# Sorted rows of a mixture of experts copied to a fixed place, as the stationary side of gate and up

## What was changed

For each pair DVE copies the two steps' 128 rows (high and low part, both 128-value chunks of a row) out of `xd`, from a row given by a register, to a fixed buffer `xw`. Gate and up are then one product for each step: the rows stand stationary at a fixed address, and the 256 columns of gate and up of the expert move past them, addressed by a register. That makes 12 matmuls of 256 columns a pair. Their result has rows on the partitions, so `h` (gate by up) is turned by PE with two fp32 transposes a pair, into a bank of its own, from which ACT and DVE make the high and low parts for the down product, which stays as it was. The gather ring goes from 6 buffers to 4, and the turned results share two banks with the turned rows. PE reads 16 expert numbers every 8 pairs (before: 8 numbers and 8 rows every 4 pairs); DVE now reads 16 row numbers every 8 pairs. `STEPS` is still 64.

```diff
-W = 128
-STEPS = 64
+W = P
+STEPS = 2 * ceil((ROWS + E * (W - 1)) // W / 2)
...
-AHEAD = 6
+AHEAD = 4
...
+        xw = [oh[:, :, :, :].rearrange("p t k e -> p (t k e)").rearrange("p (a n) -> p a n", a=2 * DC),
+              logit_work[:, AHEAD * D:6 * D].bitcast(F16).rearrange("p (a n) -> p a n", a=2 * DC)]
...
-        GU, DN, XT, YT = (4, 5), (6, 7), (2, 3), (0, 1)
+        GU, DN, XT, YT, HT = (4, 5), (6, 7), (2, 3), (2, 3), (0, 1)
         LAST_SLOT = UNITS + 4
+
+        def halves_of(u):
+
+            if u < SHARED:
+                return [gu[:, u % 2, half * 2 * P:(half + 1) * 2 * P].rearrange("p (i n) -> p i n", i=2) for half in range(2)]
+            steps = gu[:, u % 2, :].rearrange("p (i h n) -> p i h n", i=2, h=2)
+            return [steps[:, :, half, :] for half in range(2)]
...
-            def gate_up_mm(u, experts, rows):
-
+            def weights_of(expert, at, n):
+
+                cols = slice(expert * WE + at, expert * WE + at + n) if isinstance(expert, int) else bass.ds(expert + at, n)
+                return [w[:, cols] for w in (w_hi, w_lo)]
+
+            def shared_gate_up_mm(u):
+
+                pe.wait_ge(xsl_ready, u + 1)
                 if u >= 2:
                     pe.wait_ge(clipped, u - 1)
-                n = 2 * cols_of(u) // len(experts)
+                toks = slice(u * 2 * P, (u + 1) * 2 * P)
+                rows = [[xs[:, part * DC + c, toks] for part in range(2)] for c in range(DC)]
                 for half in range(2):
-                    for i, expert in enumerate(experts):
-                        dst = bank[GU[u % 2]][:, (half * len(experts) + i) * n:(half * len(experts) + i + 1) * n]
-                        mm = three(dst, [weights_of(expert, 2 * c + half) for c in range(DC)], rows[i])
+                    mm = three(bank[GU[u % 2]][:, half * 2 * P:(half + 1) * 2 * P],
+                               [weights_of(E, (2 * c + half) * P, P) for c in range(DC)], rows)
                 mm.then_inc(gu_done, 1)
+
+            def gate_up_mm(u, experts):
+
+                pe.wait_ge(staged, u - SHARED + 1)
+                pe.wait_ge(clipped, u - 1)
+                for i, expert in enumerate(experts):
+                    rows = slice(i * W, (i + 1) * W)
+                    mm = three(bank[GU[u % 2]][:, i * 2 * P:(i + 1) * 2 * P],
+                               [[xw[u % 2][:, part * DC + c, rows] for part in range(2)] for c in range(DC)],
+                               [weights_of(expert, c * 2 * P, 2 * P) for c in range(DC)])
+                mm.then_inc(gu_done, 1)
+
+            def turn_h(u):
+                pe.wait_ge(hh_ready, u + 1)
+                if u >= SHARED + 2:
+                    pe.wait_ge(ht_ready, u - 1)
+                for i in range(2):
+                    mm = pe.transpose(bank[HT[u % 2]][:, i * P:(i + 1) * P], hh[:, u % 2, i * P:(i + 1) * P], ident)
+                mm.then_inc(hturned, 1)
...
             for s in range(LAST_SLOT):
                 pair = s - SHARED
...
                 if 0 <= pair < PAIRS and pair % BLOCK == 0:
                     step_values(pair)
                 if s < SHARED:
-                    pe.wait_ge(xsl_ready, s + 1)
-                    toks = slice(s * 2 * P, (s + 1) * 2 * P)
-                    gate_up_mm(s, [E], [[[xs[:, part * DC + c, toks] for part in range(2)] for c in range(DC)]])
+                    shared_gate_up_mm(s)
                 elif s < UNITS:
-                    pe.wait_ge(xt_ready, twos_needed(pair))
-                    if pair == 0:
-                        pe.wait_ge(pad_ready, 1)
-                    gate_up_mm(s, rows_of[pair][0],
-                               [[[xd[:, part * DC + c, bass.ds(r, W)] for part in range(2)] for c in range(DC)]
-                                for r in rows_of[pair][1]])
+                    gate_up_mm(s, experts_of[pair])
                 for b in turned_back_in(s):
                     turn_back(b, s)
                 for b in turned_in(s):
                     turn_rows(b)
+                if SHARED <= s - 1 < UNITS:
+                    turn_h(s - 1)
                 if 0 <= s - 2 < UNITS:
-                    down_mm(s - 2, rows_of[s - 2 - SHARED][0] if s - 2 >= SHARED else None)
+                    down_mm(s - 2, experts_of[s - 2 - SHARED] if s - 2 >= SHARED else None)
...
+            def stage(u):
+
+                pair = u - SHARED
+                if pair == 0:
+                    dve.wait_ge(te_loaded, 2)
+                    dve.wait_ge(pad_ready, 1)
+                if pair % 8 == 0:
+                    _, values = nc.values_load_multi_w_load_instructions(
+                        r_row[0:1, 2 * pair:2 * (pair + 8)], engines=[mybir.EngineType.DVE], min_val=0, max_val=ROWS,
+                        skip_runtime_bounds_check_because="the rows were bounded where they were counted")
+                    for i in range(16):
+                        first_rows[2 * pair + i] = values[i]
+                dve.wait_ge(xt_ready, twos_needed(pair))
+                if u >= SHARED + 2:
+                    dve.wait_ge(gu_done, u - 1)
+                for i in range(2):
+                    ins = dve.tensor_copy(xw[u % 2][:, :, i * W:(i + 1) * W], xd[:, :, bass.ds(first_rows[2 * pair + i], W)])
+                ins.then_inc(staged, 1)
...
             def low_h_of(u):
                 dve.wait_ge(hth_ready, u + 1)
-                n = 2 * cols_of(u)
-                dve.tensor_tensor(hTs[:, u % 3, 1, 0:n], hh[:, u % 2, 0:n], hTs[:, u % 3, 0, 0:n],
-                                  ALU.subtract).then_inc(ht_ready, 1)
+                dve.tensor_tensor(hTs[:, u % 3, 1, :], hh[:, u % 2, :] if u < SHARED else bank[HT[u % 2]][:, 0:2 * P],
+                                  hTs[:, u % 3, 0, :], ALU.subtract).then_inc(ht_ready, 1)
...
                 for b in turned_in(s - 1):
                     low_rows(b)
+                if SHARED <= s + 1 < UNITS:
+                    stage(s + 1)
                 if 1 <= s <= UNITS:
...
             def high_h_of(u):
                 if u >= 3:
                     act.wait_ge(dn_done, u - 2)
-                act.wait_ge(hh_ready, u + 1)
-                n = 2 * cols_of(u)
-                act.activation(hTs[:, u % 3, 0, 0:n], hh[:, u % 2, 0:n], ACT.Copy).then_inc(hth_ready, 1)
+                if u < SHARED:
+                    act.wait_ge(hh_ready, u + 1)
+                    source = hh[:, u % 2, :]
+                else:
+                    act.wait_ge(hturned, u - SHARED + 1)
+                    source = bank[HT[u % 2]][:, 0:2 * P]
+                act.activation(hTs[:, u % 3, 0, :], source, ACT.Copy).then_inc(hth_ready, 1)
...
                     step_values(done)
                 for b in turned_in(s - 1):
                     high_rows(b)
+                if 1 <= s <= UNITS:
+                    high_h_of(s - 1)
                 if s < UNITS:
                     silu(s)
                 if 0 <= done < PAIRS:
...
                         take_back(b)
                 if 0 <= done < PAIRS:
                     put(s - 3, 1, rows_of[done][1])
-                if s < UNITS:
-                    high_h_of(s)
```

More of the change, by code:

```diff
@@ L33 @@
 UNITS = SHARED + PAIRS
-DIV_UP, DIV_SHIFT = 1, 7
+DIV_SHIFT = 7
 FAR = 1.0e30
@@ L271, in attn_moe_program @@
         xt_ready = sem("xt_ready")
+        staged = sem("staged")
         gu_done = sem("gu_done")
@@ L277, in attn_moe_program @@
         ht_ready = sem("ht_ready")
+        hturned = sem("hturned")
         dn_done = sem("dn_done")
@@ L341, in turned_back_in @@
             return range(twos_final(pair - 1), twos_final(pair)) if 0 <= pair < PAIRS else range(0)
-        def cols_of(unit):
-            return P if unit < SHARED else W
-        GU, DN, XT, YT = (4, 5), (6, 7), (2, 3), (0, 1)
+        GU, DN, XT, YT, HT = (4, 5), (6, 7), (2, 3), (2, 3), (0, 1)
         LAST_SLOT = UNITS + 4
+        def halves_of(u):
[3 more added lines that the diff above has]
+            return [steps[:, :, half, :] for half in range(2)]
         def turn(t):
@@ L595, in down_mm @@
                         mm = three(bank[DN[u % 2]][:, i * D:(i + 1) * D], [[hTs[:, u % 3, part, i * P:(i + 1) * P] for part in range(2)]],
-                                   [[w[:, E * WE + 4 * P:E * WE + 6 * P] for w in (w_hi, w_lo)]])
+                                   [weights_of(E, 4 * P, 2 * P)])
                 else:
@@ L604, in down_mm @@
                             at = (i * DC + c) * W
-                            mm = three(bank[DN[u % 2]][:, at:at + W], [weights_of(expert, 4 + c)],
+                            mm = three(bank[DN[u % 2]][:, at:at + W], [weights_of(expert, (4 + c) * P, P)],
                                        [[hTs[:, u % 3, part, i * W:(i + 1) * W] for part in range(2)]])
@@ L665, in _ @@
             pe.wait_ge(r_dve, 6)
-            rows_of = {}
-            BLOCK = 4
+            experts_of = {}
+            BLOCK = 8
             def step_values(pair):
```

(35 more changed lines are left out.)

## What the kernel has to compute

```python
logits = flat @ router_w.T
scores = jnp.sqrt(jax.nn.softplus(logits))
_, idx = jax.lax.top_k(scores + expert_bias, K)          # K = 4
topv = jnp.take_along_axis(scores, idx, axis=1)
...
def _clamped_swiglu(x, wg, wu, wd):
    g = jnp.clip(x @ wg.T, -ALPHA, ALPHA)                # wg, wu: 128 x 256
    u = jnp.clip(x @ wu.T, -ALPHA, ALPHA)
    return jax.nn.silu(g) * u @ wd.T                     # wd: 256 x 128
...
acc + p[:, None] * _clamped_swiglu(flat, wg, wu, wd)     # over 32 experts, then the shared one
```

## The kernel as it stood

| what | value |
|---|---|
| PE busy | 224.7 us (70%), 1808 matmuls |
| PE weight loads (PEld) | 167.9 us |
| DVE busy | 186.7 us (58%) |
| ACT busy | 138.5 us (43%) |
| POOL busy | 67.4 us (21%) |
| mean granted TensorE clock | 0.823 of full |
| share of the chain that ended last | PE 48%, DVE 25%, DMA 12%, issue 6%, ACT 5% |
| largest line in that chain | PE L447 (the matmuls of `three`), 34% |

### Profiler output for the unedited kernel

How to read it: one execution, slowest core, us unless ns; L and a number is a source line. 1 busy time by engine, 2 the same in 40 slices (tenths; PEclk the granted TensorE clock), 3 DMA queues, 4 the chain that set the end, 5 groups by cost and what they waited for, 6 DMA issues and landing times.

```text
span 320.2 us, 6035 instructions
## 1 busy us (share of the span) xinstructions
PE 224.7 (70%) x1808; PEld 167.9 (52%) x1808; DVE 186.7 (58%) x484; ACT 138.5 (43%) x333; POOL 67.4 (21%) x71
## 2 busy tenths in 40 slices
PE   0699919999826355998998989798989989610000
PEld 0354406789624343766767767575868777500000
DVE  3887784988878887565344434333444424204885
ACT  2788564667654042323354434333332423520233
POOL 0000030000000016444344400000354435660000
PEclk9999965999965557799997989989797979955555
DMA  7845655355660003112221210000021212228811
GB/s 225 341 139 164 187 168 158 98 169 152 181 208 17 0 2 98 48 57 65 66 68 35 68 33 3 2 2 0 25 79 51 79 39 75 94 98 289 268 49 49
DMA packets 16875, 31.60 MB, mean 99 GB/s; under 512 B 2512, under 2 KB 9808, under 8 KB 16848
## 3 DMA queue, kind: packets, MB, share of 16 engines
q1 hardware_dynamic: 13776, 22.84, 22.7%
q0 software_dynamic: 3072, 8.39, 8.2%
HBM read 24.93 MB, written 6.29 MB: 98 GB/s over the span
## 4 chain that ended last, share of the span: by engine, by line
PE 48%; DVE 25%; DMA 12%; issue 6%; ACT 5%; POOL 2%; SPq 1%; POOLq 0%; DVEq 0%; ACTq 0%
PE bank L447 34%; DMA front<-in_experts 6%; DVE rings L1016 4%; DVE w_lo L733 4%; PE bank L517 3%; DVE middle L1118 3%; PE bank L503 3%; DVE front L1009 3%; POOL choice_rows L424 2%; PE bank L568 2%; PE bank L482 2%; DMA out<-rings 2%; DMA middle<-in_expand 2%; ACT rings L1391 1%; ACT w_hi L1173 1%
## 5 line engine op out<-in xcount | busy, mean ns | idle before, releaser
L447 PE MATMUL bank<-front,w_hi 128*128 x512 | 77.5, 234 | 13.0 <-issue 9.6
L1016 DVE TENSOR_SCALAR rings<-bank 128x512 f32<-128x512 f32 x36 | 24.9, 692 | 80.1 <-PE bank L447 80.1
L447 PEld LDWEIGHTS bank<-front,w_hi 128*128 x512 | 40.8, 100 | 34.5 <-issue 17.7
L447 PE MATMUL bank<-front,w_lo 128*128 x256 | 57.9, 228 | 0.0
L1331 ACT ACTIVATE rings<-rings 128x256 f32<-128x256 f32 x36 | 15.0, 417 | 88.7 <-DVE rings L1016 88.7
L424 POOL DMA_INDIRECT choice_rows<-cst,home x32 | 31.2, 976 | 70.6 <-DVE cst L1044 57.7
L417 POOL DMA_INDIRECT logit_work<-x_rows,token x32 | 30.8, 963 | 55.8 <-PE bank L558 29.7
L733 DVE SCALAR_TENSOR_TENSOR w_lo<-front,w_hi 128x768 f16<-128x768 f32 x33 | 33.3, 1020 | 7.7 <-ACT w_hi L1173 7.5
L1173 ACT ACTIVATE w_hi<-front 128x768 f16<-128x768 f32 x33 | 27.6, 838 | 10.9 <-DMA front<-in_experts 10.9
L447 PE MATMUL bank<-rings,w_hi 128*128 128x128 f16 x256 | 29.6, 234 | 0.1
L447 PE MATMUL bank<-rings,w_lo 128*128 128x128 f16 x128 | 26.7, 231 | 0.0
(11 more groups left out here) (172 smaller groups left out, 380.1 us busy)
## 6 DMA issues: line engine op xcount, KB each, us to landing
front<-in_experts SPq DMA_DIRECT2D x33, 384.0 KB, 3.3
w_hi<-choice_rows SPq DMA_DIRECT2D x8, 512.0 KB, 8.4
front<-in_x SPq DMA_DIRECT2D x2, 512.0 KB, 5.0
x_rows<-z_sb SPq DMA_DIRECT2D x8, 128.0 KB, 3.4
out<-rings SPq DMA_DIRECT2D x8, 128.0 KB, 1.7
cst<-in_consts SPq DMA_DIRECT2D x1, 740.5 KB, 8.5
middle<-in_expand SPq DMA_DIRECT2D x1, 576.0 KB, 5.7
middle<-in_expand SPq DMA_DIRECT2D x1, 512.0 KB, 7.1
```

The lines of the kernel that those rows point to most:

```text
L447: mm = pe.matmul(dst, lefts[c][a_], rights[c][b_], start=(c == 0 and a_ + b_ == 0), stop=(c == n - 1 and a_ == 1))
L1016: dve.tensor_scalar(gu[:, u % 2, 0:n], bank[GU[u % 2]][:, 0:n], ALPHA * UP, -ALPHA * UP, ALU.min, ALU.max).then_inc(clipped, 1)
```

## On the chip

Faster: a run takes 6.5% less time than it did.

The changed kernel takes 300.39 us (median of 4 runs, 297.18 to 300.79), where the kernel before takes 319.7 us on the same chip. The ratio is 0.935 with a 95% interval of 0.928 to 0.941. The profiled execution took 297.18 us with a span of 295.4 us. It is the fastest of the four, while the profiled execution of the kernel before, at 321.97 us, lies above that kernel's median; so the traces show a difference of 24.8 us between the spans where the medians differ by 19.3 us.

The account below looks back on a forecast made before the run. A loop of PE and DVE was to bound the first 16 pairs, PE's queue the last 16. Gains of 7, 13 and 5 us less 1 us drain sum to 24 us; the clock gives back 12: 307 us, range 296 to 322.

Parts of the forecast that it names:

- A wide matmul would take 0.11 us, and 12 of them 1.45 us: Gate and up on PE: 256 columns take about 0.11 us, twelve with their fill 1.45 us, 1.25 us less a pair.
- The loop of the first 16 pairs would lose 0.4 us a turn, 7 us in sum: First 16 pairs, loop of PE and DVE: a gain of about 0.4 us each, 7 us together.
- 0.75 us for the copies: DVE's two copies of 512 fp16 elements, behind clip and low rows: 0.75 us, half the cost at the clip's rate.
- The last 16 pairs would gain 0.85 us each, 13 us: Last 16 pairs, without low rows: a gain of about 0.85 us each, 13 us together.
- the bound: Last 16 pairs: PE's own queue sets the pace.
- the transposes of `h`: Two added transposes a pair on PE: 0.4 us, set against the gain in gate and up.
- Eight blocks of register loads would become four, 5 us less: Register loads in the loop: eight blocks become four, saving 5 us.
- Idle gaps would hold a third of the pairs at the lower clock and give back 12 us: PE idle while DVE stages: a third of the pairs at the lower clock, giving back 12 us.
- The 0.67 from which the step argued: PE's clock where it was about half busy, taken as the sign of a lower clock during DVE's staging.
- The longer drain would cost 1 us: Drain: longer after the change, costing 1 us.
- The strongest way to a slower kernel: DVE copies one element a cycle, idle gaps keep most pairs at the lower clock: about 335 us; chance of slower 0.15.

## Afterwards

### Why the prediction was right in direction, and where its terms missed

In this part a turn is the time from DVE's clip of one pair's gate and up to the clip of the next. The main cause of the measured gain is that gate and up of a pair take 1.50 us of PE in place of 2.70 us. The columns that stream through PE are the same (24 times 128, or 12 times 256). What bound the 24 narrow matmuls was PE's instruction stream, matmuls with two or three register instructions to every three of them. With 24 narrow matmuls, the copies kept, and no register instruction in gate and up (the weights of an expert whose number is written in the program, so most rows get another expert's), the kernel took 295.45 us and a pair's gate and up 1.53 us; with the weights' register addresses back in, 312.07 us and 2.04 to 2.17 us. Half as many matmuls, each twice as wide, hide those instructions.

- **A wide matmul would take 0.11 us, and 12 of them 1.45 us.** Right: 0.11 us and 1.50 us. The step took 0.11 us for what a narrow matmul costs as well, without asking why 128 columns should need as long as 256 at 0.43 ns a column.
- **The loop of the first 16 pairs would lose 0.4 us a turn, 7 us in sum.** Too low, at 0.6 us a turn (4.2 to 3.6 us) or about 10 us. Its own terms, 1.25 us less for gate and up against 0.75 us for the copies, give 0.5 us a turn. The two copies take 0.51 us together (one alone 0.28 to 0.30 us). The Trainium skill (VectorE: DVE Perf Modes, section "What auto-detection actually checks") says that an operation with one source gets the mode of four elements a cycle where all its tensors are of 16 bits, unit step and in SBUF, with outermost dimensions both even or equal. With the cycles of the next section there, "Side-by-side: where the cycles go for N=2048 bf16", an estimate for 512 elements is 0.30 us, and the trace agrees.
- **The last 16 pairs would gain 0.85 us each, 13 us.** Also too low: 3.9 to 2.75 us is 1.1 us a turn, about 17 us. The prediction had the bound right: in the kernel before, and in most of these turns after, PE went from one piece of its own work to the next. But the transposes of `h` add 0.22 us to PE's row of work there, not 0.4 us.
- **Eight blocks of register loads would become four, 5 us less.** This step failed in the changed kernel. The way from the first to the last clip had 8.8 us beyond its regular turns before, and has 12.5 us now. The prediction counted PE's and DVE's loads and left out ACT's, which the change turns (in a part that the printed diff leaves out) from one load of 8 numbers every 4 pairs into 8 loads of 2 numbers every 8 pairs. A load takes nearly the same for so few numbers, 0.49 us for 2 and 0.55 us for 8 on ACT, so ACT stood still for 4 us, four times, and as it makes the high rows, the silu and the copies of the results, PE ran dry with it. With ACT's single load put back alone, the kernel took 287.06 us, 12 us less by the ratios, and only 1.7 us were left beyond the turns: 7 us less than before the change. So a saving of the forecast kind was there and lay hidden under ACT's stalls, though part of the 8.8 us was a lower clock behind PE's loads (gate and up of up to 3.07 us). With PE's more frequent loads put back alone the kernel took 298.31 us, no more than the changed one, but all four added blocks fell into ACT's stalls; whether the saving comes from fewer blocks or from the slack in PE's queue stays open.
- **Idle gaps would hold a third of the pairs at the lower clock and give back 12 us.** This step failed too. Gate and up took 1.48 to 1.54 us in nearly all turns on the chain of waits; one took 2.75 us and one 1.74 us, each right behind a stall of ACT in which PE had done nothing for 3.2 and 2.3 us. The granted clock was 0.97 over the pairs, above the 0.93 of before, although PE was busy for only 89.0 of 113 us. The 0.67 from which the step argued was the clock of another stage, where PE stood idle for half of the time. With ACT's stalls gone the clock was 1.00 throughout. About 12 us were given back, but by ACT's loads and not by the clock.
- **The longer drain would cost 1 us.** No trace shows it: from the last clip to the end it is 48.3 us before and 47.5 us after.

In sum the turns gained 27 us, the time beyond them grew by 3.7 us, and 23.2 us are left between the first and the last clip. That the total came out near the forecast is luck in part: a loss of the same size as the one forecast for the clock came from another cause. The strongest way to a slower kernel, copies at one element a cycle and most pairs at the lower clock, came about in neither half.

The fixed place by itself was no gain in the kernel as changed: with the rows taken straight from the sorted rows, stationary, and 256 columns moving, it took 297.32 us. With ACT's loads mended as well, though, that form took 294.0 us against 287.06 us with the copies. The regular turns of the two come to the same (98.9 and 98.5 us); without the copies PE's own queue sets the pace of nearly all turns in both halves, and every block of its register loads, 1.2 to 1.5 us, lies open.

### What to carry to other kernels

Before costing a matmul by its width, divide the stretch by the matmuls in it: narrow matmuls of 0.11 us where 0.057 us would do for the columns point to the instruction stream, and addresses from registers are the first thing to look for. Wide moving operands, or operands at fixed places, take those instructions off the path. And count register loads on every engine that the diff touches, not only on the one that the change is about: read many numbers with one load, on an engine that has slack, since a load on ACT costs about the same for 2 numbers as for 8 (on PE one of 16 took twice as long as one of 8).

### What the runs showed of the hardware that was not expected

- Three matmuls of 128 columns take 0.17 us with no register instruction between them, 0.23 us with two and 0.39 us with three. This needs no wait in front: in the second half of the kernel before, the 24 took 2.63 to 2.77 us behind other work of PE. What stands just ahead counts, though. Twelve down matmuls with eight register instructions took 1.05 to 1.17 us right behind 24 narrow ones, and 0.67 us, or 0.056 us each, behind four fp32 transposes (L568). That register instructions are done ahead while PE works on slower matmuls fits both, and was not tested by itself. The chain of waits of the kernel before has them as:

```profile
216.73 1.12 PE bank L447 x12
...
250.62 0.53 PE bank L568 x4
251.15 0.67 PE bank L447 x12
```
- A register load took 0.49 us for 2 numbers and 0.55 us for 8 on ACT, 0.59 us for 8 and 1.12 us for 16 on PE, and 1.21 us for 16 on DVE.
- In the changed kernel with ACT's single load put back, PE was busy for 85.5 of 102 us, with a short wait before each gate and up of the first half, and the granted clock was 1.00 (2.4 GHz) over the whole of the pairs; in the kernel before, with PE busy for 124.3 of 137 us, it was 0.93. There it was 0.59 over 173 to 177 us and 0.74 over 188 to 192 us, behind stops of 1.21 and 1.18 us for register loads; but without the copies and with ACT's single load, stops of 1.2 to 1.5 us left it at 1.00. Why the busier one had the lower clock was not tested.
